# Second group's softmax exponential finished by squares on ScalarE, with its weights turned one chunk later

**Profiler page.** One profiled execution on the slowest core, in us unless ns is written; L12 is line 12 of the kernel. 1 busy time (PEld: TensorE's weight loads), 2 busy tenths in 40 slices (PEclk: granted clock), 3 DMA queues, 4 the chain that ended last, 5 costly groups with the idle time before them and its releaser, 6 DMA issues.

```text
span 133.5 us, 3244 instructions; the slowest of 8 cores (133.2 to 133.7 us)
## 1 busy us (share of the span) xinstructions
PE 121.8 (91%) x1041; PEld 98.2 (74%) x1044; DVE 104.3 (78%) x355; ACT 82.6 (62%) x206; POOL 72.5 (54%) x91
## 2 busy tenths in 40 slices
PE   6986999999899799977999999959999999999992
PEld 2364777787677477743676998859798999999981
DVE  1488999999899863488777798989788968887572
ACT  3044599998857796674864655446464386667730
POOL 8505777989434669922470066226654156566740
PEclk9999999999999999999999999999999999999999
DMA  3647899500008089500000000000000010000001
GB/s 109 172 93 242 242 223 283 217 0 2 5 0 231 6 222 242 165 2 0 5 0 0 0 0 5 2 2 0 0 5 0 0 39 5 2 5 0 0 2 39
DMA packets 5074, 8.57 MB, mean 64 GB/s; under 512 B 671, under 2 KB 2848, under 8 KB 5058
## 3 DMA queue, kind: packets, MB, share of 16 engines
q1 hardware_dynamic: 4834, 8.16, 21.7%
q0 software_dynamic: 80, 0.14, 0.8%
q10 hardware_dynamic: 144, 0.07, 0.2%
HBM read 8.25 MB, written 0.26 MB: 64 GB/s over the span
## 4 chain that ended last, share of the span: by engine, by line
PE 74%; DVE 14%; ACT 6%; issue 3%; DVEq 0%; ACTq 0%
PE bank L1765 12%; PE bank L307 7%; PE bank L309 7%; PE bank L308 7%; PE bank L1426 6%; PE bank L1591 5%; PE bank L1437 4%; PE bank L1448 4%; ACT a_p L746 2%; ACT a_p L743 1%; PE bank L1736 1%; PE bank L1574 1%; PE bank L1562 1%; PE bank L1617 1%; PE bank L1499 1%
## 5 line engine op out<-in xcount | busy, mean ns | idle before, releaser
L858 ACT ACTIVATE si<-bank 128x256 f32<-128x256 f32 x48 | 18.5, 384 | 16.5 <-PE bank L309 15.3
L1200 DVE TENSOR_TENSOR gated<-bank,si 128x256 f32<-128x256 f32 x48 | 20.1, 419 | 6.5 <-ACT si L858 6.3
L642 POOL TENSOR_TENSOR agl<-gated,agh 128x256 f16<-128x256 f32 x22 | 14.8, 671 | 12.0 <-ACT agh L868 11.8
L627 POOL TENSOR_TENSOR a_p<-a_p 77x512 f16<-77x512 f32 x13 | 14.8, 1154 | 2.3 <-ACT a_p L746 1.8
L1765 PE MATMUL bank<-l_w,gated 128*128 128x128 f32 x104 | 15.8, 276 | 0.1
L1765 PEld LDWEIGHTS bank<-l_w,gated 128*128 128x128 f32 x104 | 13.6, 191 | 0.6 <-DVE x L1226 0.3
L307 PE MATMUL bank<-xh,w1l 128*128 128x256 f16 x48 | 13.1, 273 | 0.0
L309 PE MATMUL bank<-xh,w1h 128*128 128x256 f16 x48 | 13.1, 273 | 0.0
L309 PE MATMUL bank<-xh,w2h 128*128 128x256 f16 x48 | 13.1, 273 | 0.0
L308 PE MATMUL bank<-xl,w1h 128*128 128x256 f16 x48 | 13.1, 273 | 0.0
L307 PE MATMUL bank<-xh,w2l 128*128 128x256 f16 x48 | 13.1, 273 | 0.0
(11 more groups left out here) (237 smaller groups left out, 342.8 us busy)
## 6 DMA issues: line engine op xcount, KB each, us to landing
ring<-in_w SPq DMA_DIRECT2D x8, 384.0 KB, 11.2
l_w<-in_w SPq DMA_DIRECT2D x4, 384.0 KB, 7.5
wf<-in_wf SPq DMA_DIRECT2D x1, 526.5 KB, 4.8
ring<-in_ws SPq DMA_DIRECT2D x2, 256.0 KB, 7.7
we<-in_ws SPq DMA_DIRECT2D x1, 512.0 KB, 10.3
a_wa<-in_wa SPq DMA_DIRECT2D x3, 128.0 KB, 4.4
wl<-in_wl SPq DMA_DIRECT2D x1, 265.0 KB, 5.1
x<-in_x SPq DMA_DIRECT2D x1, 256.0 KB, 3.2
```

Of the source, the lines that this page charges most:

```text
L627: nc.gpsimd.tensor_tensor(p2[:, u % 4, :], p32[:, u % 2, :], p1[:, u % 4, :], ALU.subtract)\
L642: nc.gpsimd.tensor_tensor(agl[:, n % HALVES, :], ag[:, n % SLOTS, :], agh[:, n % HALVES, :], ALU.subtract).then_inc(ag_low.sem, 1)
L858: nc.scalar.activation(si[:, n % 2, :], bank_h1[n % 2][:, 0:GT], ACT.Silu).then_inc(si_ready.sem, 1)
L1200: nc.vector.tensor_tensor(out, bank_h2[n % 2][:, 0:GT], si[:, n % 2, :], ALU.mult)\
```

**Old kernel.**

| what | value |
|---|---|
| time, median of 3 runs | 136.41 us (136.2 to 136.55) |
| the profiled execution's own time | 136.37 us |
| its span in the profile, slowest core | 133.7 us (cores 133.2 to 133.7) |
| granted clock of the cores | 0.998 to 1.0 |
| busy: PE | 121.8 us (91%) |
| busy: PEld, the weight loads | 98.2 us (74%) |
| busy: DVE | 104.3 us (78%) |
| busy: ACT | 82.6 us (62%) |
| busy: POOL | 72.5 us (54%) |
| chain that ended last | PE 74%, DVE 14%, ACT 6%, issue 3% |

**Task.**

```python
# x: (32, 128, 128), ctx_1024: (32, 77, 128)
x = x + tanh(g_xattn[0]) * _L0_xattn_ref(_layernorm(x), ctx_1024, ...)
x = x + tanh(g_ffn[0])   * _L0_ffn_ref(_layernorm(x), ...)
x = x + tanh(g_xattn[1]) * _L1_xattn_ref(_layernorm(x), ctx_1024, ctx_1024, Wq, bq, Wk, bk, Wv, bv)
x = x + tanh(g_ffn[1])   * _L1_ffn_ref(_layernorm(x), Wg, routing_bias, W1, W2, W3, Ws1, Ws2, Ws3)

def _L1_xattn_ref(q, k, v, Wq, bq, Wk, bk, Wv, bv):
    qp, kp, vp = q @ Wq.T + bq, k @ Wk.T + bk, v @ Wv.T + bv
    attn = softmax(qp @ kp.T / sqrt(128), axis=-1)
    return attn @ vp

def _L1_ffn_ref(x, Wg, routing_bias, W1, W2, W3, Ws1, Ws2, Ws3):
    # 8 experts of width 341, the 4 best of each token, and one shared expert
    weights = softmax over the 4 best of (x @ Wg.T + routing_bias)
    out = swiglu(x, Ws1, Ws2, Ws3)
    return out + sum over e of weights[..., e] * swiglu(x, W1[e], W2[e], W3[e])
```

**Modification.** For the second group: the negated row maximum goes in as the bias of the Tanh, one Tanh for each batch, in place of a subtraction on VectorE; the factor 1/8 is folded into the query weights and bias (the first group's Exp multiplies it out again). The halving (`Identity` with scale -0.5 and bias 0.5) and the unfolding (`Square` with bias -1, then `Square`) are ScalarE's. The second reciprocal stands behind the product of chunk 10 and no longer ahead of it. The weights are turned behind chunk 12 (before 11), and attended behind 13 (before 12); the totals, the residual and the norm's moments move one chunk later, the norm's rows one chunk earlier (15 for 16). GpSimd waits for the norm's rows before it goes on with the weight subtractions, and makes two small constants.

```diff
@@ -384,7 +384,7 @@
         zeroed = signal("zeroed")
         exponent_set = signal("exponent_set")
         norms_seeded = signal("norms_seeded", 10)
-        tables_zeroed, sel1_zeroed, rows_zeroed = signal("tables_zeroed", 4), signal("sel1_zeroed"), signal("rows_zeroed", 2)
+        tables_zeroed, sel1_zeroed, rows_zeroed = signal("tables_zeroed", 6), signal("sel1_zeroed"), signal("rows_zeroed", 2)
         x_biased = signal("x_biased", G)
         idle_ready = signal("idle_ready")
 
@@ -422,6 +422,7 @@
 
         bqs, bvt = sb("bqs", [128, 1]), sb("bvt", [128, D])
         kt, v1 = sb("kt", [D, AS]), sb("v1", [S, AT])
+        half_one = sb("half_one", [128, 2])
         centre, wc = sb("centre", [D, D]), sb("wc", [D, D])
         keys_in, key_bias = sb("keys_in", [D, AS]), sb("key_bias", [T, AS])
         top, tot = sb("top", [T, NB]), sb("tot", [T, NB])
@@ -435,7 +436,7 @@
         k1_made, k1_ready, v1_made, v1_ready = (signal(n) for n in ("k1_made", "k1_ready", "v1_made", "v1_ready"))
         fold_made, fold_ready, s_steps = signal("fold_made", 3), signal("fold_ready", 3), signal("s_steps", NB + 1)
         s_made, ss1_ready, ex1_ready, ex1_tanh = (signal(n) for n in ("s_made", "ss1_ready", "ex1_ready", "ex1_tanh"))
-        ex1_steps = signal("ex1_steps", 6)
+        ex1_steps = signal("ex1_steps", 5)
         tot_steps, p_turned, pt_ready, o_made, a_bias = (
             signal("tot_steps", 3), signal("p_turned"), signal("pt_ready"), signal("o_made"), signal("a_bias"))
         a_done, l1_made = signal("a_done", NB), signal("l1_made")
@@ -680,6 +681,8 @@
                 nc.gpsimd.memset(sel0[:, :], 0.0).then_inc(tables_zeroed.sem, 1)
                 nc.gpsimd.memset(router0.parts[:, :, :], 0.0).then_inc(tables_zeroed.sem, 1)
                 nc.gpsimd.memset(router1.parts[:, :, :], 0.0).then_inc(tables_zeroed.sem, 1)
+                nc.gpsimd.memset(half_one[:, 0:1], 0.5).then_inc(tables_zeroed.sem, 1)
+                nc.gpsimd.memset(half_one[:, 1:2], -1.0).then_inc(tables_zeroed.sem, 1)
                 pool.wait_ge(const_in.sem, 32)
                 nc.gpsimd.tensor_scalar(centre[:, :], ident, 1.0, -1.0 / D, ALU.mult, ALU.add)\
                     .then_inc(tables_zeroed.sem, 1)
@@ -729,6 +732,7 @@
                 for i in range(W3_FIRST):
                     w3_low_(i)
                 b_norm.pool_inverse(nc, pool, 1, exponent)
+                pool.wait_ge(b_norm.rows.sem, b_norm.rows.upto(1))
                 for i in range(W3_FIRST, W3_STEPS):
                     w3_low_(i)
                 for n in SPLIT:
@@ -814,7 +818,7 @@
 
                 def fold_weight():
                     act.wait_ge(fold_made.sem, 1)
-                    nc.scalar.mul(wc[:, :], bank_c[:, 0:D], D ** -0.5).then_inc(fold_ready.sem, 1)
+                    nc.scalar.mul(wc[:, :], bank_c[:, 0:D], TANH_SCALE * D ** -0.5).then_inc(fold_ready.sem, 1)
 
                 def fold_keys():
                     act.wait_ge(fold_made.sem, 2)
@@ -830,10 +834,23 @@
                         act.wait_ge(p_turned.sem, g)
                         act.wait_ge(tot_steps.sem, tot_steps.upto(g - 1, 1))
                     if g:
-                        nc.scalar.activation(ex1[:, :, :], ss1[:, :, :], ACT.Tanh, scale=TANH_SCALE)\
-                            .then_inc(ex1_tanh.sem, 1)
+                        for t in range(NB):
+                            nc.scalar.activation(ex1[:, t, :], ss1[:, t, :], ACT.Tanh, bias=top[:, t:t + 1])\
+                                .then_inc(ex1_tanh.sem, 1)
+                        act.wait_ge(ex1_tanh.sem, NB)
+                        act.wait_ge(tables_zeroed.sem, 6)
+                        nc.scalar.activation(ss1[:, :, :], ex1[:, :, :], ACT.Identity, bias=half_one[:, 0:1],
+                                             scale=-0.5).then_inc(ex1_steps.sem, 1)
                     else:
-                        nc.scalar.activation(ex1[:, :, :], ss1[:, :, :], ACT.Exp).then_inc(ex1_ready.sem, 1)
+                        nc.scalar.activation(ex1[:, :, :], ss1[:, :, :], ACT.Exp, scale=1 / TANH_SCALE)\
+                            .then_inc(ex1_ready.sem, 1)
+
+                def a_unfold():
+                    act.wait_ge(ex1_steps.sem, 1 + NB)
+                    nc.scalar.activation(ex1[:, :, :], ss1[:, :, :], ACT.Square, bias=half_one[:, 1:2])\
+                        .then_inc(ex1_steps.sem, 1)
+                    act.wait_ge(ex1_steps.sem, 2 + NB)
+                    nc.scalar.activation(ex1[:, :, :], ex1[:, :, :], ACT.Square).then_inc(ex1_steps.sem, 1)
 
                 def a_turned(g):
                     act.wait_ge(p_turned.sem, g + 1)
@@ -906,7 +923,7 @@
                     if u == QUADS:
                         act.wait_ge(wl_in.sem, 16)
                         act.wait_ge(gate_tanh.sem, 1)
-                        nc.scalar.mul(bqs[:, :], lcol("bq"), D ** -0.5).then_inc(small_ready.sem, 1)
+                        nc.scalar.mul(bqs[:, :], lcol("bq"), TANH_SCALE * D ** -0.5).then_inc(small_ready.sem, 1)
                         nc.scalar.mul(bvt[:, :], lcol("bv"), tg[:, 1:2]).then_inc(small_ready.sem, 1)
                     if u in (5, 8, 11):
                         piece_high_((5, 8, 11).index(u))
@@ -990,6 +1007,8 @@
                     if n == 6:
                         a_turned_rows(1)
                     if n == 11:
+                        a_unfold()
+                    if n == 12:
                         a_turned(1)
                     if n == 17:
                         b_high(1)
@@ -1125,32 +1144,23 @@
                                                        scalar=a_norm.inverse(g, t), in1=key_bias[:, b * S:(b + 1) * S],
                                                        op0=ALU.mult, op1=ALU.add).then_inc(s_steps.sem, 1)
                     dve.wait_ge(s_steps.sem, s_steps.upto(g, NB))
-                    nc.vector.tensor_reduce(top[:, :], ss1[:, :, :], AX.X, ALU.max).then_inc(s_steps.sem, 1)
-                    dve.wait_ge(s_steps.sem, s_steps.upto(g))
-                    nc.vector.tensor_tensor(ss1[:, :, :], ss1[:, :, :],
-                                            top.rearrange("t (b o) -> t b o", o=1).to_broadcast([T, NB, S]),
-                                            ALU.subtract).then_inc(ss1_ready.sem, 1)
-
-                def a_halve():
-                    dve.wait_ge(ex1_tanh.sem, 1)
-                    nc.vector.tensor_scalar(ss1[:, :, :], ex1[:, :, :], -0.5, 0.5, ALU.mult, ALU.add)\
-                        .then_inc(ex1_steps.sem, 1)
+                    if g:
+                        nc.vector.tensor_reduce(top[:, :], ss1[:, :, :], AX.X, ALU.max, negate=True)\
+                            .then_inc(ss1_ready.sem, 1)
+                    else:
+                        nc.vector.tensor_reduce(top[:, :], ss1[:, :, :], AX.X, ALU.max).then_inc(s_steps.sem, 1)
+                        dve.wait_ge(s_steps.sem, s_steps.upto(g))
+                        nc.vector.tensor_tensor(ss1[:, :, :], ss1[:, :, :],
+                                                top.rearrange("t (b o) -> t b o", o=1).to_broadcast([T, NB, S]),
+                                                ALU.subtract).then_inc(ss1_ready.sem, 1)
 
                 def a_invert(t):
                     dve.wait_ge(ex1_steps.sem, 1)
                     nc.vector.reciprocal(ss1[:, t, :], ss1[:, t, :]).then_inc(ex1_steps.sem, 1)
 
-                def a_unfold():
-                    dve.wait_ge(ex1_steps.sem, 1 + NB)
-                    nc.vector.tensor_scalar(ex1[:, :, :], ss1[:, :, :], -1.0, None, ALU.add).then_inc(ex1_steps.sem, 1)
-                    for k in range(2):
-                        dve.wait_ge(ex1_steps.sem, 1 + NB + k + 1)
-                        nc.vector.tensor_tensor(ex1[:, :, :], ex1[:, :, :], ex1[:, :, :], ALU.mult)\
-                            .then_inc(ex1_steps.sem, 1)
-
                 def a_totals(g):
                     if g:
-                        dve.wait_ge(ex1_steps.sem, 6)
+                        dve.wait_ge(ex1_steps.sem, 5)
                     else:
                         dve.wait_ge(ex1_ready.sem, 1)
                     if g:
@@ -1366,9 +1376,6 @@
                     for k in range(len(SUMS)):
                         if sum_end(k) - 1 in due(n - 1, DOWN_LAG):
                             add_sum(k)
-                    if n == 10:
-                        a_invert(1)
-
                     router_steps = router1.plan[slice(*ROUTER_STEPS.get(n, (0, 0)))]
                     for k in router_steps[:1]:
                         router1.vector_step(nc, dve, 1, k)
@@ -1395,17 +1402,16 @@
                     if n == 8:
                         a_shift(1)
                     if n == 9:
-                        a_halve()
                         a_invert(0)
                     if n == 10:
-                        a_unfold()
-                    if n == 11:
+                        a_invert(1)
+                    if n == 12:
```

(10 more changed lines are left out.)

**Outcome.** New time over old: 0.9962, so close to no change.

| | kernel before | changed kernel |
|---|---|---|
| time, median | 136.21 us (8 runs, 135.92 to 136.55) | 135.71 us (8 runs, 135.50 to 135.96) |
| ratio to before | | 0.9962 (95% interval 0.9949 to 0.9975) |
| profiled execution's own time | 136.37 us | 135.96 us |
| spans of its eight cores | 133.2 to 133.7 us | 132.4 to 133.7 us |
| busy DVE / ACT on the page of the profile | 104.3 / 82.6 us | 103.0 / 83.7 us |

The change makes the kernel faster by 0.50 us, 0.38%. The profiled execution is the slowest of the eight; its cores differ by 1.3 us where those of before differ by 0.5. Of these 1.3 us, 0.85 are there before the change acts: the cores start the second group's score shift (VectorE's first instruction on that group's attention scores) between 82.96 and 83.81 us, in the kernel before between 83.15 and 83.64. The rest is a part of what follows.

A forecast was written before the change was run, and what follows sets the result against it. TensorE was taken to set the pace from 74 us on. One more chunk before the turn, 1.10 us, less 0.25 for later weights, gave near 0.85; a little off for Silu and the copy: 135.6 us, range 135.2 to 136.3.

The forecast's parts named there:

- the turn's place: Turn of the second group's weights: TensorE does one more chunk (1.10 us) before asking; with weights 0.25 later, near 0.85 us gained.
- the serial chain: Second group's softmax, up to its weights: hardly shortens, weights at about 88.5 us, 0.25 later than before.
- feared table load before Square: Rival at ScalarE's squares: table loaded there and back, 1.28 us each, time near 137.9 us; no chance given.
- GpSimd's held-back subtractions: GpSimd's weight subtractions, held until the norm's rows are made: they have until chunk 24 to catch up, counted as nothing.
- the rows without GpSimd beside them: Second group's norm rows, made earlier without GpSimd: relieve VectorE, which isn't the limit there, counted as nothing.

**Why the prediction was right, and where a term was missing.**

The prediction gave 135.6 us with a range of 135.2 to 136.3. The kernel took 135.71 us against 136.21 before, 0.50 us less. That the time was met to 0.1 us is in part luck: the forecast was a gain of 0.8 us from the 136.41 us then known, the gain was 0.50 us, and the kernel before came out 0.20 us faster when it was timed beside the changed one.

**Main cause: the turn's place, with the totals'.** TensorE sets the pace in the chunk loop, and it sat 1.38 us idle for the second group's softmax weights. The change lets it do one more chunk (1.10 us) first. The weights are ready at nearly the same time as before, 4.72 us after the score shift (VectorE's first instruction on the second group's scores) against 4.60, and TensorE waits 0.39 us for them. The stretch of three chunks with the turn of the weights shrank from 5.57 to 4.59 us, by 0.98 us. Two runs show that this is the place and not the engine of the exponential. The changed kernel with turn, attending, totals, residual and moments at their old chunks, and all else of the change kept, took 136.18 us, no faster than before that can be told. The kernel before with the same steps moved and its exponential left on VectorE took 135.60 us (ratio 0.9948, interval 0.9930 to 0.9965), as fast as the changed kernel. With the softmax totals left at their old chunk it took 136.46 us, no faster than before: TensorE then waited 0.43 us for VectorE's sums, which add a down product to `x` and free its bank. The prediction put the gain on the turn's place alone and never named the totals; the change moved them too. That this is what let the gain come is shown for the kernel with VectorE's exponential, and was not tried in the changed kernel itself.

**Right in the prediction: the place as what pays, the serial chain as no shorter, and nearly the size of that term.** It said that the weights would come at 88.5 us, 0.25 us later than before, that TensorE would ask at 88.0 and wait 0.5 us, and that this is worth 0.85 us. They came at 88.53 us on the slowest core, which had reached the score shift 0.17 us late; from the score shift on they were 0.12 us later than before. The wait was 0.39 us and the term 0.98 us. The prediction took every new instruction of ScalarE at 0.33 us at most; the Identity and the first Square took 0.42 us each. The feared table load before Square did not come: the trace has one load of ScalarE's table from 60 us on, in both kernels, ahead of the loop. The price of that rival, near 137.9 us, was not worked out either: its turn at 89.8 us is 1.5 us later than the one before, but TensorE would have done a chunk of 1.10 us more by then, and what the late Silu costs the prediction didn't count. For Identity the Trainium skill ("ScalarE: Activation LUTs", section "Table sets: the hidden batching unit") says that such cheap functions are in every set; the trace agrees, as no load stands before it.

**Wrong: GpSimd's held-back subtractions, counted as nothing.** The prediction said that VectorE is not the limit there and that the subtractions have until chunk 24 to catch up. They did catch up, but VectorE paid. They run as a train of seven into the router's step, VectorE's comparison there takes 0.73 to 0.77 us instead of 0.45, the gate product comes late, and TensorE's chunk takes 1.53 us instead of 1.25: 0.28 us lost where nothing else comes on top. On five of eight cores of the profiled execution a further subtraction started 0.05 to 0.06 us ahead of the router's shift (VectorE's subtraction of the largest logit), which took 0.65 us instead of 0.16, and on the slowest core that chunk took 2.06 us, 0.5 us more. With one more wait of GpSimd, which puts subtractions 9 to 11 behind the shift, the comparison took 0.28 us, the chunk 1.21 us, and the kernel 135.28 us, 0.84% under before. That is 0.43 us under the changed kernel, more than the 0.3 us by which the gain fell short of the forecast 0.8.

The Trainium skill ("SBUF — State Buffer", section "SBUF: two separate sides") says that of a VectorE instruction with two inputs in SBUF and a GpSimd instruction that reads SBUF, whichever starts first gets their shared ports for the whole instruction and "the other fully blocks". The trace agrees on the five cores: the shift, which has two such inputs, ends within 0.04 us of the subtraction that had started 0.05 to 0.06 us before it. On the other three the profile puts the subtraction's start 0.01 to 0.02 us ahead and the shift takes 0.16 us all the same, so a start this close doesn't tell which engine gets the ports.

**Also counted as nothing, and worth something: the rows without GpSimd beside them.** VectorE makes the second group's norm rows in 0.60 us for 1.17 while GpSimd waits, and the chunk in which they are turned 1.37 us for 1.58. Without GpSimd's wait for them the changed kernel took 136.01 us instead of 135.71, and that chunk 1.81 us.

**Two smaller losses.** The chunk behind the turn of the rows takes 1.87 us for 1.74, and one chunk of the second group 1.25 us for 1.10. In the first TensorE waits 0.08 us for VectorE's sums; the rest of it stays open. The second (1.23 to 1.25 us) stands in all five kernels with the exponential on ScalarE and in none of the others; some 2 us before it VectorE sits 0.32 to 0.34 us idle, for nothing that the profile shows. Its cause stays open.

The account on a core whose router shift was not held: -0.98 (place) -0.21 (rows) +0.13 +0.28 (comparison) +0.15 = -0.63 us from chunk 11 to the end; on the slowest core, where it was held, it is -0.16 us. The kernel's time, set by its slowest core, fell by 0.50 us, between the two; how often a core in an ordinary execution has its shift held these runs show only roughly.

**What to carry to other kernels.**

When an engine that sets the pace waits for a side chain, first move the point where it asks, together with the side engine's work that only follows from it (here the totals): moved without them, the gain turned into a 0.4 to 0.8 us wait for VectorE's sums, which they delayed. Then look at what each idle engine next door does in the new order. Work that can wait should be held out of every stretch where another engine's short instructions stand on the path, and not only out of the one that was noticed: with GpSimd's subtractions held behind the router's shift, the time from the score shift to the last Silu fell by 0.95 us against the kernel before, and without it by 0.6 us, or by 0.1 us on the cores whose shift was held. Moving arithmetic to the engine with more idle time gained nothing by itself that can be told (136.18 us); the kernel with the turn and the totals moved, the exponential on VectorE and GpSimd held off it was the fastest, at 135.09 us.

**What the runs showed of the hardware that was not expected.**

- Whether GpSimd holds a VectorE instruction can hang on less than 0.1 us, and differs between cores of one execution: the router's shift took 0.65 us on the five cores where GpSimd's subtraction started 0.05 to 0.06 us ahead of it, and 0.16 us on the three where that was 0.01 to 0.02 us. It moved the last Silu by 0.5 us.
- Instructions of VectorE that were stretched beside GpSimd: the norm's rows (from 0.34 us each to 0.53 and 0.71), the subtraction of one ahead of the squarings (from 0.23 to 0.40 us), two squarings (from 0.67 to 1.03 us) and the router's comparison (from 0.28 to 0.77 us). The `TENSOR_REDUCE` over 154 elements that makes the totals took 0.30 us either way.
- On ScalarE, Square over 154 elements took 0.42 us with a bias from memory and 0.33 us without, and Identity with such a bias 0.42 us too: so the bias cost 0.09 us. The Tanh, split in two for its bias, took 0.61 us for both parts, instead of 0.33.
